# Convolution on four shifted copies of the projected rows, and plain fp32 products in place of split halves

## The diff under test

The projection is no longer folded into the convolution weights. Each sample's normalised rows are multiplied by the input projection in plain fp32, ScalarE copies the product into SBUF (one of two buffers, three zero columns ahead of it), and four transfers per sample, one for each tap, copy it shifted by 0 to 3 columns into the four quarters of the partitions of a second tile. There each group of 32 channels has its four taps on 128 partitions, and its convolution is one fp32 product with a 128x32 matrix. The projection's columns are reordered in the packed weights so that channel c of group r lies in partition 4c+r. The shifted copies lie in the second half of `w2`, whose expert weights are loaded after the last convolutions; the other expert loads are issued one after each sample's transfers. The gate is two plain fp32 products, and the high and low halves are gone. The order of the pieces within a slot, the PSUM banks and the distance of the pieces (the pipeline starts at slot -6, before at -3) are laid anew on all engines.

```diff
-            for c in range(IC):
-                mm(ps[:, 1 + c, :], w_h[:, c, :], conv_bd[:, c, :, :]).then_inc(conv_m_mm, 1)
...
+        taps_of = [w2[:, 8 + 4 * i:12 + 4 * i, :, :].rearrange("p e k d -> p (e k d)")
+                   .rearrange("p (r c t) -> p r c t", r=P // CG, c=IC) for i in range(2)]
...
-        FIRST, LAST = -3, NS + 1
+        FIRST, LAST = -6, NS + 1
...
+            def spread_taps(b):
+
+                wait(sp, ev["p_ok"], b + 1)
+                wait(sp, ev["conv_mm"], b - 1)
+                for k in range(K):
+                    sp.dma_start(taps_of[b % 2][CG * k:CG * k + CG, :, :, :], p_of[b % 2][:, :, k:k + T]
+                                 ).then_inc(taps_in[b % 2], 16)
...
+            for b in range(NS):
+                spread_taps(b)
+                if b == 0:
+                    load_x(3)
+                if b == 1:
+                    load_xres(1)
+                    sp.dma_start(lw[:, :], late_w).then_inc(late_in, 16)
+                if 2 <= b < 12:
+                    load_experts((0, 1, 2, 3, 4, 5, 6, 7, 9, 10)[b - 2])
...
+                if exists(t + 3):
+                    wait(act, ev["p_mm"], t + 4)
+                    if t + 3 >= 2:
+                        act.wait_ge(taps_in[(t + 3) % 2], K * 16 * ((t + 3) // 2))
+                    nc.scalar.mul(p_of[(t + 3) % 2][:, :, K - 1:K - 1 + T], p_ps, 0.5).then_inc(ev["p_ok"], 1)
...
+            def in_product(b):
+                if first(b):
+                    pe.wait_ge(setup_in[1], 16)
+                wait(pe, ev["hn_ok"], b + 1)
+                wait(pe, ev["pT_ok"], b - 4)
+                wait(pe, ev["p_ok"], b)
+                for c in range(IC):
+                    ins = mm(p_ps[:, c, :], w_in[:, c, :], hn_t[:, :])
+                ins.then_inc(ev["p_mm"], 1)
+
             def gate(b):
-                if first(b):
-                    keep_warm(4, 6)
-                wait(pe, ev["hnlow_ok"], b + 1)
                 wait(pe, ev["gsilu_ok"], b)
                 for c in range(IC):
-                    for n, (wp, xp) in enumerate(PARTS):
-                        ins = mm(gate_ps[:, c, :], w_gate_p[wp][:, c, :], hn_p[xp][:, K - 1:K - 1 + T], n == 0,
-                                 n == len(PARTS) - 1)
+                    ins = mm(gate_ps[:, c, :], w_in[:, IC + c, :], hn_t[:, :])
                 ins.then_inc(ev["gate_mm"], 1)
 
-            def conv(b, c):
-                wait(pe, ev["h_ok"], b)
-                for k in range(K):
-                    for n, (wp, xp) in enumerate(PARTS):
-                        ins = mm(conv_ps[c], conv_m[wp][:, c, k, :], hn_p[xp][:, k:k + T], k == 0 and n == 0,
-                                 k == K - 1 and n == len(PARTS) - 1)
-                ins.then_inc(ev["conv_mm"] if c == IC - 1 else ev["conv0_mm"], 1)
+            def conv(b):
+                wait(pe, ev["ys_ok"], b)
+                pe.wait_ge(taps_in[b % 2], K * 16 * (b // 2 + 1))
+                for c in range(IC):
+                    for r in range(P // CG):
+                        ins = mm(conv_ps[CG * r:CG * r + CG, c, :], conv_w[:, c * (P // CG) + r, :],
+                                 taps_of[b % 2][:, r, c, :])
+                ins.then_inc(ev["conv_mm"], 1)
...
             def slot(t):
+                if exists(t + 3):
+                    norm_to_features(t + 3)
+                if exists(t + 1):
+                    conv(t + 1)
+                if exists(t):
+                    project_mlp(t)
+                if exists(t + 2):
+                    gate(t + 2)
...
+                if exists(t + 3):
+                    in_product(t + 3)
...
-                    v.tensor_copy(hn_p[0][:, K - 1:K - 1 + T], hn_t[:, :]).then_inc(ev["hnhigh_ok"], 1)
...
-                    v.tensor_tensor(hn_p[1][:, K - 1:K - 1 + T], hn_t[:, :], hn_p[0][:, K - 1:K - 1 + T].bitcast(F32),
-                                    ALU.subtract).then_inc(ev["hnlow_ok"], 1)
```

More of the change, by code:

```diff
@@ L8 @@
 F32 = mybir.dt.float32
-F32R = mybir.dt.float32r
 ALU = mybir.AluOpType
@@ L49 @@
 SETUP_PARTS, SETUP_W = columns([
-    ("ident", P), ("c_t", NS), ("slot_t", S), ("vec", 17), ("pad", 3), ("w_h", IC * D), ("conv_w", IC * K * CG),
-    ("wmod", 6 * D), ("d_wq", D), ("w_gate_t", I), ("mask_j", H), ("mask_r", HPC),
+    ("ident", P), ("c_t", NS), ("slot_t", S), ("vec", 17), ("pad", 3), ("wmod", 6 * D),
+    ("w_in", 2 * I), ("conv_w", G * CG), ("d_wq", D), ("mask_j", H), ("mask_r", HPC),
     ("fc_t", IC * D), ("out_t", IC * D), ("cproj", IC * D), ("d_wk_t", D), ("d_wv", D), ("d_wo", D), ("c_wq", D),
     ("c_wo", D)])
-SETUP_LOADS = (0, SETUP_PARTS["wmod"][0], SETUP_PARTS["fc_t"][0], SETUP_W)
-X_LOADS = (0, 2, 4, 10, NS)
+SETUP_LOADS = (0, SETUP_PARTS["w_in"][0], SETUP_PARTS["fc_t"][0], SETUP_W)
+X_LOADS = (0, 1, 4, 6, NS)
+XRES_LOADS = (0, 4, NS)
 LATE_PARTS, LATE_W = columns([
@@ L172, in adaln_block_kernel @@
         n1 = carve(TT, D)
-        hn_p = sb_parts("hn_p", K - 1 + T)
+        p_of = [sb(f"p_{i}", IC, K - 1 + T) for i in range(2)]
         hn_t = carve(T)
@@ L235, in bank @@
             return v
-        gate_ps = bank(0, IC, T)
-        conv_ps = (bank(1, T), bank(5, T))
+        hn_ps = bank(0, T)
+        av_ps = bank(0, HPC, S)
+        s_ps = bank(1, HC, T)
         hT_ps = bank(2, TT, I)
[L240 to L246, removed]
+        out_ps = bank(2, T)
+        conv_ps = bank(3, IC, T)
+        y_ps = bank(3, TT, D)
+        p_ps = bank(4, IC, T)
+        pT_ps = bank(4, TT, HS)
+        yT_ps = bank(4, T)
+        gate_ps = bank(5, IC, T)
         x1_ps = bank(6, TT, D)
@@ L255, in adaln_block_kernel @@
         s2_ps_of = [bank(0, TT, HS), bank(6, TT, HS)]
-        q_ps_of = [bank(1, T), bank(5, T)]
+        q_ps_of = [bank(5, T), bank(3, T)]
         setup_in = [sem(f"setup_in{i}") for i in range(3)]
         x_in_sem = [sem(f"x_in{i}") for i in range(4)]
-        xres_in = sem("xres_in")
+        xres_in = [sem(f"xres_in{i}") for i in range(2)]
+        taps_in = [sem(f"taps_in{i}") for i in range(2)]
         late_in = sem("late_in")
         expert_in = sem("expert_in")
-        zeroed = sem("zeroed")
         means_ok = sem("means_ok")
-        conv_bd_ok = sem("conv_bd_ok")
-        conv_m_ok = sem("conv_m_ok")
         mod_ok = sem("mod_ok")
-        gate_high_ok, conv_low_ok = sem("gate_high_ok"), sem("conv_low_ok")
         fc_c_ok = sem("fc_c_ok")
-        (c_tanh_ok, c_ready, conv_m_mm, slot_q_mm, mod_mm, fc_g_ok, fc_mean_mm, slot_bd_ok, key_q_mm, out_m_mm,
+        (c_tanh_ok, c_ready, slot_q_mm, mod_mm, fc_g_ok, fc_mean_mm, slot_bd_ok, key_q_mm, out_m_mm,
          bias_mm, dve_chain) = (sem(n) for n in [
-             "c_tanh_ok", "c_ready", "conv_m_mm", "slot_q_mm", "mod_mm", "fc_g_ok", "fc_mean_mm", "slot_bd_ok",
+             "c_tanh_ok", "c_ready", "slot_q_mm", "mod_mm", "fc_g_ok", "fc_mean_mm", "slot_bd_ok",
              "key_q_mm", "out_m_mm", "bias_mm", "dve_chain"])
@@ L314, in load_x, with load_xres, load_experts @@
                 sp.dma_start(x_in[:, b, :, :], x_tok[:, b, :, :]).then_inc(x_in_sem[i], 16)
+            def load_xres(i):
+                b = slice(XRES_LOADS[i], XRES_LOADS[i + 1])
+                sp.dma_start(xres[:, b, :], x_feat[:, b, :]).then_inc(xres_in[i], 16)
+            def load_experts(i):
+                e, (dst, src) = slice(4 * (i // 3), 4 * (i // 3) + 4), ((w1, e_w1), (wg, e_wg), (w2, e_w2))[i % 3]
+                sp.dma_start(dst[:, e], src[:, e]).then_inc(expert_in, 16)
+            def spread_taps(b):
[4 more added lines that the diff above has]
+                                 ).then_inc(taps_in[b % 2], 16)
+            load_x(0)
             load_setup(0)
-            load_x(0)
             load_setup(1)
+            load_x(1)
             load_setup(2)
[L320 to L327, removed]
+            load_x(2)
+            load_xres(0)
+            for b in range(NS):
[7 more added lines that the diff above has]
+                    load_experts((0, 1, 2, 3, 4, 5, 6, 7, 9, 10)[b - 2])
             sp.wait_ge(ev["n1_ok"], NS)
@@ L333, in _ @@
                                  ).then_inc(expert_in, 16)
+            for i in range(2):
+                sp.wait_ge(ev["conv_mm"], NS - 1 + i)
+                load_experts(3 * (2 + i) + 2)
             for t in range(NS):
@@ L342, in _ @@
             nc.gpsimd.memset(means[:, :], 1.0 / I).then_inc(means_ok, 1)
-            nc.gpsimd.memset(conv_bd[:, :, :, :], 0.0).then_inc(zeroed, 1)
             nc.gpsimd.memset(eps[:, :], EPS)
             nc.gpsimd.memset(half_neg[:, :], -0.5)
-            for x in hn_p:
-                nc.gpsimd.memset(x[:, 0:K - 1].bitcast(F32), 0.0)
+            for x in p_of:
+                nc.gpsimd.memset(x[:, :, 0:K - 1], 0.0)
             nc.gpsimd.memset(he_t[:, :, :], 0.0).then_inc(pool_ready, 1)
@@ L364, in slot @@
                     rsqrt(mvh, veh, rsh, ev["mvh_ok"], ev["veh_ok"], ev["rsh_ok"], t + 1)
-                if exists(t + 3):
```

(229 more changed lines are left out.)

120 lines of the change are left out of this document (34 added, 86 removed).

## What the kernel has to compute

```python
h = layernorm(x) * (1 + ca) + sa                 # per sample, 256 x 128
p = h @ in_proj_w.T                              # 128 -> 512
h, gate = p[..., :256], silu(p[..., 256:])
# 8 groups of 32 channels, 4 taps, causal (padding 3 on the left)
conv = conv1d(h.T, conv_w, groups=8) + conv_b
h = conv.T * gate
m = silu(layernorm(h) @ fc_w.T + fc_b) @ cproj_w.T + cproj_b
x = x + ga * ((m + h) @ out_w.T)
# then layernorm, slot attention, 16 experts, attention back, and out = x + gb * ...
```

## Where the time went without the edit

| what | value |
|---|---|
| time, median of 3 runs (range) | 266.58 us (266.03 to 271.84) |
| profiled execution, its span | 266.13 us, 264.3 us |
| busy: TensorE, VectorE, ScalarE, GpSimd | 247.0, 201.4, 134.6, 104.1 us |
| gate's tanh on ScalarE (line 480), one per sample: first and last start | 14.6, 158.4 us |
| VectorE cast to the high half, subtraction for the low half (per sample) | 278, 393 ns |
| first expert product | 191.46 us |
| transfers | 23.1 MB; about 420 GB/s between 13 and 46 us |
| eight loads of 256 KB, each into 32 partitions, issue to landing | median 4.7 us (four), 7.5 us (the other four) |

### Profiler output for the unedited kernel

One profiled execution on the slowest core, in us unless ns is written; L12 is line 12 of the kernel. 1 busy time (PEld: TensorE's weight loads), 2 busy tenths in 40 slices (PEclk: granted clock), 3 DMA queues, 4 the chain that ended last, 5 costly groups with the idle time before them and its releaser, 6 DMA issues.

```text
span 264.3 us, 5397 instructions
## 1 busy us (share of the span) xinstructions
PE 247.0 (93%) x1870; PEld 215.7 (82%) x1870; DVE 201.4 (76%) x676; ACT 134.6 (51%) x330; POOL 104.1 (39%) x205
## 2 busy tenths in 40 slices
PE   6879899999999999999999999897999989999983
PEld 5669789999999999999999998664745778888872
DVE  3756688888988988988988896644455279999990
ACT  2211254455455554554545545375545427777772
POOL 2201344234324424514523522310100048999983
PEclk9899999999999999999999999999999999999999
DMA  6999999300000000000000095000000000111111
GB/s 217 373 425 419 421 420 421 125 6 0 2 0 2 0 1 2 0 2 0 4 0 0 4 211 108 2 0 0 2 0 2 2 0 20 49 56 41 60 42 60
DMA packets 6506, 23.14 MB, mean 88 GB/s; under 512 B 720, under 2 KB 2896, under 8 KB 4816
## 3 DMA queue, kind: packets, MB, share of 16 engines
q1 hardware_dynamic: 6480, 22.81, 23.4%
HBM read 20.71 MB, written 2.10 MB: 86 GB/s over the span
## 4 chain that ended last, share of the span: by engine, by line
PE 81%; DVE 8%; ACT 5%; issue 2%; POOL 1%; DMA 1%; POOLq 0%; DVEq 0%; ACTq 0%
PE ps L577 66%; PE ps L580 15%; DMA sw<-setup_w 1%; ACT prob L457 1%; DVE conv_bd L918 1%; DVE sth L980 1%; POOL rs L355 1%; DVE work L1077 1%; DVE conv_bd L1125 1%; ACT h_all L447 1%; DVE mx L1022 0%; DVE work L1157 0%; ACT L506 0%; DVE prob L1050 0%; DVE conv_m_low L933 0%
## 5 line engine op out<-in xcount | busy, mean ns | idle before, releaser
L580 PE MATMUL ps<-sw,work 128*128 128x128 f32 x258 | 43.0, 278 | 3.5 <-DVE work L1077 0.9
L580 PEld LDWEIGHTS ps<-sw,work 128*128 128x128 f32 x258 | 30.0, 141 | 9.3 <-issue 2.2
L577 PE MATMUL ps<-hn_p_high,conv_m_high 128*128 128x256 f32 x128 | 37.5, 293 | 0.0
L577 PE MATMUL ps<-hn_p_low,conv_m_high 128*128 128x256 f32 x128 | 36.1, 282 | 0.0
L577 PE MATMUL ps<-hn_p_high,conv_m_low 128*128 128x256 f32 x128 | 36.0, 282 | 0.0
L361 POOL COPY xres<-work 128x256 f32<-128x256 f32 x16 | 6.3, 396 | 59.5 <-DVE work L1042 59.5
L457 ACT ACTIVATE prob<-ps,ebias 128x256 f32<-128x256 f32 x32 | 14.9, 470 | 23.9 <-DVE ebias L1026 23.9
L577 PEld LDWEIGHTS ps<-hn_p_high,conv_m_high 128*128 128x128 f32 x128 | 24.3, 190 | 0.0
L577 PEld LDWEIGHTS ps<-hn_p_high,conv_m_low 128*128 128x128 f32 x128 | 24.2, 189 | 0.0
L577 PEld LDWEIGHTS ps<-hn_p_low,conv_m_high 128*128 128x128 f32 x128 | 24.1, 188 | 0.0
L355 POOL TENSOR_TENSOR rs<-ve,half_neg 128x2 f32<-128x2 f32 x32 | 22.4, 701 | 2.5
(11 more groups left out here) (160 smaller groups left out, 663.4 us busy)
## 6 DMA issues: line engine op xcount, KB each, us to landing
w<-e_w SPq DMA_DIRECT2D x8, 1024.0 KB, 26.8
wg<-e_wg SPq DMA_DIRECT2D x4, 1024.0 KB, 25.9
xres<-x_feat SPq DMA_DIRECT2D x1, 2048.0 KB, 15.5
out<-xres SPq DMA_DIRECT2D x16, 128.0 KB, 1.7
x_in<-x_tok SPq DMA_DIRECT2D x2, 768.0 KB, 10.4
x_in<-e_b SPq DMA_DIRECT2D x4, 256.0 KB, 4.7
x_in<-e_bg SPq DMA_DIRECT2D x4, 256.0 KB, 7.5
sw<-setup_w SPq DMA_DIRECT2D x1, 704.0 KB, 7.8
```

The source lines that it names most:

```text
L577: return nc.tensor.matmul(dst, lhs, rhs, start=first, stop=last)
L580: return nc.tensor.transpose(dst, src, ident)
```

## Timing with the edit

The kernel now needs 7.0% more time.

The changed kernel takes 285.26 us (median of 4 runs, 284.24 to 286.3) against 266.93 us: ratio 1.070, 95% interval 1.064 to 1.076. It is slower, outside the range that was forecast.

The account below looks back on a forecast made before the run. TensorE was taken to set the pace between about 40 and 160 us. From 266.6 us, minus 15 (TensorE), plus 2 (new waits), minus 3 (start) gave 250 us, range 242 to 259.

Parts of the forecast that it names:

- The transfers: Shifted copies, 1 MB per sample in 1 KB pieces beside expert weights: no steady cost in the sum; no row showed their rate.
- a first wait: Before the first sample: waiting for the tap transfers takes back some of the gain from dropped weight folding, leaving 3 us.
- the other way: Strongest way to slower: copies at 100 GB/s take 10 us, over 12 with weights; TensorE waits; about 295 us; slower 0.06.
- The pieces: Copies within SBUF: 1 MB per sample moves in 1 KB pieces, named within the strongest way to a slower kernel.
- TensorE's saving: Per sample between first and last gate: 3.6 us of split products becomes 2.6, a sample 8.6 us; 15 us over 15 periods.
- new waits: Allowance in the sample loop: 0.1 to 0.2 us per sample, 2 us in all.
- VectorE stayed below TensorE: Per sample, VectorE loses the cast and subtraction, 0.7 us of 8.5, staying just under TensorE at 7.8 of 8.6.
- The start and the end: Before the first sample, dropped weight folding leaves a 3 us gain; the end, from about 191 us, stays.

## Looking back

### Why the prediction was wrong

The main cause of the slowdown: each of the four transfers per sample writes a block of 32 neighbouring partitions, and so they run at 116 to 120 GB/s. One sample's 1.05 MB takes all 16 DMA engines 8.6 us, and with the expert weights beside it a sample takes 10.4 us (nine periods from 52.97 to 146.61 us), where it took 9.60 before. With the copies laid into every fourth partition (from here on: spread), and nothing else changed but the matching order of the weights, the transfers take 3.0 us, a sample 9.03 us, and the kernel 261.7 us in place of 285.26. The Trainium skill, page "SBUF — State Buffer", section "Door 1: The DMA port swizzle", says that partitions 0 to 31 reach only 8 of SBUF's 16 ports for transfers, and that 1 MiB went at 189 GB/s there against 328 into all 128. The traces agree in direction, and lose more: 116 against about 340 GB/s. Why more than half is lost no run here shows; spreading the copies also leaves them within three partitions of their source, and no run tells the distance from the block.

**The transfers (the step that failed).** The prediction let them hide behind a sample's work and charged only a first wait; it priced the other way at 10 us per sample, over 12 with expert weights, and 295 us, and gave any slowdown of over 2% a chance of 0.06, for want of a row with the rate. That way came: 8.6 us alone, 10.4 with the weights, 285 us. The overlap failed, and the chance was wrong. That the price came near is luck: 100 GB/s was supposed without a row, with short pieces as the danger, and the pieces are not the main cause. The profile before held a row that should have raised the chance: eight loads of 256 KB into 32 partitions each, issued from 151.4 to 154.6 us, of which the later four took 7.5 us to land. From 154 to 160 us, with the DMA engines full, these loads ran at 220 GB/s, about half the 420 of the loads into all partitions. A block of 32 was already slow there, though less so, and without any source partition, as these loads come from memory; they also read each row for 32 partitions, which no run set apart.

**The pieces.** The prediction named 1 KB pieces as the danger. With one run of 2060 bytes in place of two of 1024 the copies took 7.2 us of the engines per sample in place of 8.6, where spreading them took 3.0; the kernel took 281.05 us (275.37 to 285.24). So the pieces make 1.4 of the 5.6 us that the changed kernel's transfers lose. The Trainium skill, page "DMA: Bandwidth & Descriptors", section "Why small descriptors are slow (HBM only)", says that transfers within SBUF do not suffer from small pieces. Here they do a little, by a sixth of 8.6 us.

**TensorE's saving.** The forecast was 3.6 us of split products for 2.6 us, and 8.6 us a sample, with 0.1 to 0.2 us of new waits. The direction held, the size was off: with the copies spread, or with the copies moved for two samples only, a sample takes 9.03 us. That is a gain of 0.57 us a sample, not 1.0. The timeline of TensorE shows where, first before, then in one period of the kernel whose transfers write all 128 partitions:

```profile
115.42 0.36 PE L577 MATMUL ps<-hn_p_high,conv_m_high 128*128 128x256 f32 x1
...
116.94 0.60 PE L580 MATMUL ps<-sw,work 128*128 128x128 f32 x4
...
118.27 1.06 PE L577 MATMUL ps<-fc_c,work 128*128 128x128 f32 x8
119.09 0.36 PE L577 MATMUL ps<-hn_p_high,w_gate_p_high 128*128 128x256 f32 x1
```

```profile
81.90 1.07 PE L595 MATMUL ps<-w,sw 128*32 128x256 f32 x16
82.90 0.70 PE L595 MATMUL ps<-work,out_m 128*128 128x256 f32 x2
83.44 1.03 PE L595 MATMUL ps<-work,sw 128*128 128x256 f32 x4
84.30 0.42 PE L598 MATMUL ps<-sw,work 128*128 128x128 f32 x2
...
85.88 1.10 PE L595 MATMUL ps<-work,sw 128*128 128x256 f32 x4
86.82 1.05 PE L595 MATMUL ps<-fc_c,work 128*128 128x128 f32 x8
87.80 0.66 PE L595 MATMUL ps<-prob_t,val 128*64 128x128 f32 x8
```

The exchange itself came out nearly as reckoned. The split products took 3.75 us a sample (109.49 to 111.72 and 115.42 to 116.94 in the trace before); the new ones take 2.80: the eight narrow ones 1.00 (81.90 to 82.90, where 0.88 were reckoned from the experts' products), the gate's two 0.86, the projection's two 0.94. That saves 0.95 us. But the products that the change does not touch now take 6.23 us a sample in place of 5.85. The single one behind the narrow products takes 0.54 us against 0.43, the eight records of the MLP's first product (`fc_c`) 0.98 (86.82 to 87.80) against 0.82 (118.27 to 119.09). These 0.38 us are the term that the allowance of 0.1 to 0.2 was too small for. TensorE's matmuls show no wait for another engine in this period; that the products lose time where one kind follows another is likely, but no run isolated it. VectorE stayed below TensorE, as forecast: 13.08 us of 15 with the copies spread.

**The start and the end.** Three us were to be gained before the first sample. With the copies spread nothing is gained there: the first gate (its tanh on ScalarE) starts at 15.50 us against 14.55. The first three periods take 25.5 us against 28.8, of which 1.7 are three times the steady gain of 0.57. The end was taken as unchanged; from the last gate to the first expert product it takes 36.1 us in the changed kernel and its four variants, however fast their transfers, against 33.0 before. In that stretch TensorE waits 3.4 us for ScalarE's copies of the queries, where it waited 0.2 us before; no run isolated it.

The sum with the copies spread: +0.9 at the first gate, -10.4 over the 15 periods (133.5 us against 143.9), +3.1 at the end make -6.4, and the first expert product indeed starts at 185.07 against 191.46 us. So with fast transfers too the kernel, at 261.7 us, lies above the range of 242 to 259 us. The slow transfers add 24.5 us to those 15 periods (158.0 against 133.5), which turns -6.4 into the +18.1 measured.

### What to carry to other kernels

Before a copy within SBUF is put into a loop, reckon it in us of all DMA engines per iteration, together with whatever else the queue carries, and look for a row with the same destination; the bytes say little. When a transfer must fill only some partitions, lay them across the whole width (every fourth one) and permute the other operand to match, rather than into a block of neighbours: here this alone was worth 23.6 us. When the order of the pieces is laid anew, allow some tenths of a us per iteration for the products that the change does not touch: here 0.38.

### What the runs showed of the hardware that was not expected

A copy within SBUF in 1 KB pieces runs at some 330 to 370 GB/s when its 32 destination partitions are spread, not far from the 420 GB/s of the long loads from memory, and at 116 when they are neighbours. An unrelated load shares the damage: an expert load of 1 MB landed after 17.5 us beside the slow copies and after about 6 beside the fast ones.

From 20 to 30 us TensorE was granted 0.52 of its full clock in the changed kernel, close to the lower of its two levels (1.2 of 2.4 GHz), although it was busy for all 10.00 us; before that it was busy for 8.03 of 10 us, at 0.50. With the copies spread the clock was 0.93 in the same stretch. With the copies moved for two samples only, so with slow transfers at the start alone, it was 0.54 and the first period took 13.3 us in place of 10.4. Yet the low clock explains little of the loss over the first three periods (37.5 us against 25.5 with the copies spread). The chain that ended last in the changed kernel waits there for the second sample's copies, with an input load of 1280 KB issued just ahead of them:

```profile
20.35 15.64 DMA w<-p
36.12 4.22 PE ps L595 x22
```

TensorE, slow as it was, stood idle for 3.0 us before 36.12. And an execution with the copies moved for two samples only whose mean granted clock was 0.993 took 268.16 us, no less than the 267.96 us of one at 0.959. How much the clock costs on the rest of that chain was not separated.
